# Attention values in runs of eight products, row tiles handed over in halves, and fewer TensorE fillers

## What was changed

The values are issued as one run of eight products (two key tiles of four heads) in every second step, so the loop has seven runs of eight instead of thirteen of four, and the last set follows as two runs of four. The parts of the maxima lie in a tile of 128 columns instead of 32, so that their turn is a product over the whole width of the array. At the entries of both MoEs VectorE writes the normalized rows in two halves of 128 columns with an increment of the semaphore behind each, and each turn waits for its half alone; the output product of the attention is cut by columns into two banks, 128 and 129 wide. Of the fillers, two are left out ahead of the first MoE, one between the halves of the output product, and one behind it.

```diff
--- before.py
+++ after.py
@@ -220,7 +220,7 @@
         q_tables = sb("q_tables", [P, 2, FREQS])
         mx = sb("mx", [P, NH])
         m_rest = sb("m_rest", [P, NH])
-        m_parts = sb("m_parts", [P, MAX_GROUPS, BLOCK], BF16)
+        m_parts = sb("m_parts", [P, MAX_GROUPS, P], BF16)
         recip = sb("recip", [P, NH])
         attn = sb("attn", [P, NH, HD])
         attn_t = sb("attn_t", [P, HALVES, T])
@@ -272,7 +272,7 @@
         G_BANKS, U_BANKS, T_BANKS = (bank[3], bank[4]), (bank[5], bank[6]), (bank[7], bank[1])
         Q_BANKS, QT_BANKS = (bank[7], bank[0]), (bank[4], bank[5], bank[6], bank[3])
         S1_BANKS, S2_BANKS, MT_BANK, O_BANKS = bank[0:3], (bank[4], bank[5], bank[6]), bank[7], (bank[3], bank[3], bank[7], bank[1])
-        MT_BANKS_DVE, OT_BANKS, AT_BANKS, Z_BANK = (bank[7], bank[1], bank[2]), (bank[5], bank[6]), (bank[0], bank[4]), bank[3]
+        MT_BANKS_DVE, OT_BANKS, AT_BANKS, Z_BANKS = (bank[7], bank[1], bank[2]), (bank[5], bank[6]), (bank[0], bank[4]), (bank[3], bank[7])
         YGATE_BANK, K_BANK, V_BANK, Q_MEAN = bank[6], bank[7], bank[4], bank[2][:, D:2 * D]
 
         MOE = {"m0": dict(chunks=CHUNKS0, nr=E + 1, gate=2, features=F0),
@@ -315,7 +315,7 @@
 
         def group_cols(j, part):
 
-            at = part * HG + 2 * GROUP_PAIRS * j % HG
+            at = STACK + part * HG + 2 * GROUP_PAIRS * j % HG
             return slice(at, at + 2 * GROUP_PAIRS)
 
         def rotated_queries(e, ch, half, raw, done):
@@ -450,7 +450,7 @@
                 ch.behind()
                 ch.then(pool.tensor_scalar(ang_part[:, :], turns[:, :], -ROUND, part, ALU.add, ALU.mult))
                 ch.behind()
-                pool.wait_ge(norm["m0"]["xn_ready"], 1)
+                pool.wait_ge(norm["m0"]["xn_ready"], 2)
                 ch.then(pool.tensor_tensor(ang, ang, ang_part[:, :], ALU.subtract),
                         ang_ready if part == TWO_PI_LO else None)
 
@@ -884,8 +884,10 @@
 
 
             ch.behind()
-            ch.then(dve.scalar_tensor_tensor(xn[:, :], y_gated[:, :], m0_mean[:, :], x_in[:, :], ALU.subtract, ALU.add),
-                    norm["m0"]["xn_ready"])
+            for half in range(2):
+                cols = slice(half * P, (half + 1) * P)
+                ch.then(dve.scalar_tensor_tensor(xn[:, cols], y_gated[:, cols], m0_mean[:, :], x_in[:, cols],
+                                                 ALU.subtract, ALU.add), norm["m0"]["xn_ready"])
             norm_stats("m0", xn)
             ch.then(dve.tensor_tensor(xs["m0"][:, :], y_gated[:, :], x_in[:, :], ALU.add))
 
@@ -950,12 +952,13 @@
                 ch.behind()
                 ch.then(dve.tensor_tensor(attn[:, heads, :], o_half[:, :, 0:HD],
                                           recip[:, heads].unsqueeze(2).broadcast_to([P, NH // 2, HD]), ALU.mult), attn_ready)
-            dve.wait_ge(o_ready, 1)
-
-            ch.then(dve.scalar_tensor_tensor(xn[:, :], Z_BANK[:, 0:D], gate[:, 1:2], x_at_b[:, :], ALU.mult, ALU.add),
-                    norm["m1"]["xn_ready"])
+            for half in range(2):
+                cols = slice(half * P, (half + 1) * P)
+                dve.wait_ge(o_ready, half + 1)
+                ch.then(dve.scalar_tensor_tensor(xn[:, cols], Z_BANKS[half][:, 0:P], gate[:, 1:2], x_at_b[:, cols],
+                                                 ALU.mult, ALU.add), norm["m1"]["xn_ready"])
             norm_stats("m1", xn)
-            ch.then(dve.scalar_tensor_tensor(m1_mean[:, :], Z_BANK[:, D:D + 1], gate[:, 1:2], mv_b[:, 0:1], ALU.mult, ALU.add),
+            ch.then(dve.scalar_tensor_tensor(m1_mean[:, :], Z_BANKS[1][:, P:P + 1], gate[:, 1:2], mv_b[:, 0:1], ALU.mult, ALU.add),
                     m1_mean_ready)
             ch.behind()
             ch.then(dve.tensor_scalar(xs["m1"][:, :], xn[:, :], m1_mean[:, :], None, ALU.add))
@@ -971,11 +974,14 @@
 
             def turn(k):
 
-                pe.wait_ge(x_at_ready if k == "at" else norm[k]["xn_ready"], 1)
                 rows = xs["at"] if k == "at" else xn
                 if k == "m0":
                     pe.wait_ge(v_copied, 2)
                 for e in range(HALVES):
+                    if k == "at":
+                        pe.wait_ge(x_at_ready, 1)
+                    else:
+                        pe.wait_ge(norm[k]["xn_ready"], e + 1)
                     pe.transpose(XNT_BANKS[e][:, 0:T], rows[:, e * P:(e + 1) * P], ident_f[:, :]).then_inc(
                         norm[k]["xnt_ready"], 1)
                 keep_warm(2, bank[2] if k == "m1" else bank[3])
@@ -1076,7 +1082,7 @@
                     for t in range(2):
                         last = pe.matmul(K_BANK[:, t * L:(t + 1) * L], w_k[:, t * P:(t + 1) * P], ctx_k, start=True, stop=True)
                     last.then_inc(k_ready, 1)
-            keep_warm(5, bank[0])
+            keep_warm(3, bank[0])
 
             def experts(k):
                 s, n, nr = moe[k], MOE[k]["chunks"], MOE[k]["nr"]
@@ -1173,7 +1179,7 @@
                 if 0 < j <= ROWS_BY_ACT:
                     pe.wait_ge(m_copied, j)
                 to = MT_BANK if j < ROWS_BY_ACT else MT_BANKS_DVE[j - ROWS_BY_ACT]
-                pe.matmul(to[STACK:, 0:T], m_parts[:, j, :], ident_b, start=True, stop=True).then_inc(m_turned_ready, 1)
+                pe.matmul(to[:, 0:T], m_parts[:, j, :], ident_b, start=True, stop=True).then_inc(m_turned_ready, 1)
 
             def scores_less_max(m):
                 j = m // GROUP_PAIRS
@@ -1205,15 +1211,23 @@
                                  start=(g in FIRST_IN_BANK and kt == 0), stop=(g % 2 == 1 and kt == 1),
                                  skip_group_check=True)
 
-            def values(g, turn):
-
-                pe.wait_ge(exp_done, 2 * g + (1 + turn if g == SETS - 1 else 2))
+            def values(g):
+
+                pe.wait_ge(exp_done, 2 * g + 2)
                 if g == 0:
                     pe.wait_ge(q_copied, 8)
-                for s, kt in [(2 * turn + s, kt) for kt in range(2) for s in range(2)] if g == SETS - 1 else [
-                        (s, turn) for s in range(4)]:
-                    last = head_values(g, s, kt)
-                if turn:
+                for kt in range(2):
+                    for s in range(4):
+                        last = head_values(g, s, kt)
+                last.then_inc(pv_done, 1)
+
+            def last_values(pair):
+
+                pe.wait_ge(exp_done, PAIRS - 1 + pair)
+                for kt in range(2):
+                    for s in range(2):
+                        last = head_values(SETS - 1, 2 * pair + s, kt)
+                if pair:
                     last.then_inc(pv_done, 1)
 
             def rows_turned(r):
@@ -1236,9 +1250,11 @@
             def out_product(half):
                 pe.wait_ge(attn_copied, half + 1)
                 pe.wait_ge(wout_centred, 1)
-                last = pe.matmul(Z_BANK[:, 0:D + 1], attn_t[:, half, :], w_out[:, half, :], start=(half == 0), stop=(half == 1))
-                if half:
-                    last.then_inc(o_ready, 1)
+                for cols, to in ((slice(0, P), Z_BANKS[0]), (slice(P, D + 1), Z_BANKS[1])):
+                    last = pe.matmul(to[:, 0:cols.stop - cols.start], attn_t[:, half, :], w_out[:, half, cols],
+                                     start=(half == 0), stop=(half == 1))
+                    if half:
+                        last.then_inc(o_ready, 1)
 
             for i in range(3):
                 queries(i)
@@ -1253,21 +1269,20 @@
                     queries(QUERIES_AT[step])
                 if 0 <= step - LAG_EXP < PAIRS:
                     scores_less_max(step - LAG_EXP)
-                if step >= LAG_VALUES:
-                    values((step - LAG_VALUES) // 2, (step - LAG_VALUES) % 2)
+                if step >= LAG_VALUES and (step - LAG_VALUES) % 2 == 0:
+                    values((step - LAG_VALUES) // 2)
             for r in range(2):
                 rows_turned(r)
-            for v in range(PAIRS + LAG_EXP - LAG_VALUES, PAIRS):
-                values(v // 2, v % 2)
+            for pair in range(2):
+                last_values(pair)
             rows_turned(2)
             attn_turn(0)
             rows_turned(3)
             out_product(0)
-            keep_warm(1, bank[2])
             attn_turn(1)
             keep_warm(1, bank[2])
             out_product(1)
-            keep_warm(3, bank[2])
+            keep_warm(2, bank[2])
 
             turn("m1")
             experts("m1")
```

## What the kernel has to compute

```python
x = x + tanh(g_xattn[0]) * ssm(ctx_1024, layernorm(x), ...)          # a selective scan, gated by silu(z)
x = x + tanh(g_ffn[0]) * moe0(layernorm(x), ...)                     # 8 experts of 176, top 2, plus a shared one of 704
x = x + tanh(g_xattn[1]) * attention(layernorm(x), ctx_1024, pos)    # below
x = x + tanh(g_ffn[1]) * moe1(layernorm(x), ...)                     # 8 experts of 176, top 2

def attention(x, ctx, pos):          # 32 heads of 8 features, 256 keys
    q = rope((x @ Wq).reshape(b, n, 32, 8), pos)
    k, v = split(ctx @ Wkv); k = rope(k, pos)
    w = softmax(einsum("bqhd,bkhd->bhqk", q, k) / sqrt(8))
    return einsum("bhqk,bkhd->bqhd", w, v).reshape(b, n, 256) @ Wout + bout
```

## Where the time went without the edit

| | |
|---|---|
| time, median of 3 | 114.72 us (114.36 to 124.86) |
| the profiled execution | 114.1 us; span 110.7 to 111.5 us by core |
| granted TensorE clock by core | 0.985 to 1.000 |
| PE busy | 97.3 us (87%) |
| DVE busy | 72.7 us (65%) |
| ACT busy | 71.2 us (64%) |
| POOL busy | 40.1 us (36%) |

### Its profile

The page is one execution under the profiler, slowest core; times in us unless marked ns, Lnnn a source line. Parts: engine busy times, 40 slices in busy tenths (PEclk is TensorE's granted clock), DMA queues, the critical chain, the costliest instruction groups (busy, mean ns, idle before and its releaser), DMA issues.

```text
span 111.3 us, 2038 instructions; the slowest of 8 cores (110.7 to 111.5 us)
## 1 busy us (share of the span) xinstructions
PE 97.3 (87%) x707; PEld 62.8 (56%) x707; DVE 72.7 (65%) x171; ACT 71.2 (64%) x148; POOL 40.1 (36%) x73
## 2 busy tenths in 40 slices
PE   5968668789558899999999998899999999999990
PEld 2424426349437745666769754546665545667870
DVE  1295999999999796995531148499787424933201
ACT  4188968997876246698759630799998727233310
POOL 7322239999997958000000005466510000000000
DMA  2989999999999998101348660000000000000001
GB/s 64 237 226 302 290 301 319 326 315 318 306 361 343 319 327 321 52 6 48 93 112 171 153 130 3 6 0 0 6 0 6 0 0 0 3 0 0 0 0 47
DMA packets 5689, 15.33 MB, mean 138 GB/s; under 512 B 848, under 2 KB 2512, under 8 KB 5584
## 3 DMA queue, kind: packets, MB, share of 16 engines
q1 hardware_dynamic: 5680, 15.21, 45.4%
HBM read 14.69 MB, written 0.52 MB: 137 GB/s over the span
## 4 chain that ended last, share of the span: by engine, by line
PE 56%; DVE 23%; ACT 7%; issue 6%; DMA 3%; POOL 1%; SPq 0%; DVEq 0%; POOLq 0%
PE bank L1098 22%; PE bank L1121 11%; DVE room L777 11%; PE bank L1203 5%; DMA early<-in_x_batch 3%; DVE room L762 3%; PE bank L1193 3%; PE bank L1111 3%; PE bank L1164 3%; PE bank L970 2%; PE bank L1059 2%; ACT room L644 2%; PE bank L1154 2%; ACT room L650 2%; PE bank L1239 1%
## 5 line engine op out<-in xcount | busy, mean ns | idle before, releaser
L1098 PE MATMUL bank<-w_gu,xnt 128*128 128x384 f32 (+4 forms) x80 | 25.2, 461 | 0.0
L1098 PEld LDWEIGHTS bank<-w_gu,xnt 128*128 128x128 f32 x80 | 14.7, 189 | 8.2 <-issue 0.8
L970 PE MATMUL bank<-warm 128*128 128x512 bf16 x65 | 17.7, 402 | 1.2 <-DVE mean_of L698 1.2
L777 DVE TENSOR_TENSOR_SCAN room<-bank,room 128x512 f32<-128x512 f32 x16 | 18.2, 1202 | 0.1
L876 DVE SCALAR_TENSOR_TENSOR moe_room<-moe_room,weight,bank 128x176 f32<-128x176 f32 (+9 forms) x25 | 7.7, 357 | 12.5 <-ACT moe_room L593 12.5
L541 ACT ACTIVATE bank<-delta,a_col 128x255 f32<-128x255 f32 x32 | 13.6, 464 | 3.4 <-DVE room L777 2.4
L1121 PE MATMUL bank<-w_down,moe_room 128*128 128x256 f32 (+1 forms) x56 | 13.6, 381 | 0.0
L1059 PE MATMUL bank<-ident_f,room 128*128 128x128 f32 x64 | 9.0, 286 | 5.0 <-POOL room L427 5.0
L418 POOL TENSOR_TENSOR room<-du,b_wide 128x1024 f32<-128x1024 f32 x5 | 11.8, 2361 | 2.3 <-DVE du L752 2.3
L593 ACT ACTIVATE moe_room<-bank,rstd_m 128x384 f32<-128x384 f32 (+2 forms) x10 | 5.5, 555 | 10.3 <-PE bank L1098 10.3
L912 DVE TENSOR_REDUCE mx<-bank 128x2 f32<-128x512 f32 x16 | 10.0, 684 | 2.5 <-PE bank L1164 2.4
(11 more groups left out here) (182 smaller groups left out, 144.7 us busy)
## 6 DMA issues: line engine op xcount, KB each, us to landing
w_gu<-in_gu SPq DMA_DIRECT2D x6, 768.0 KB, 16.0
w_down<-in_down SPq DMA_DIRECT2D x8, 384.0 KB, 15.8
k_stack<-scratch SPq DMA_DIRECT2D x8, 192.0 KB
w_gu<-in_gu SPq DMA_DIRECT2D x1, 777.0 KB, 9.2
w_gu<-in_gu SPq DMA_DIRECT2D x1, 776.0 KB, 16.6
kvs<-in_kv SPq DMA_DIRECT2D x1, 514.0 KB, 6.6
w_down<-in_down SPq DMA_DIRECT2D x2, 256.0 KB, 18.1
w_gu<-in_gu SPq DMA_DIRECT2D x1, 512.0 KB, 16.5
```

Source lines behind the costliest of these rows:

```text
L777: ch.then(dve.tensor_tensor_scan(states[:, g % 3, j, :, :].rearrange("p e l -> p (e l)"), DA_BANKS[n % 3][:, :], dbu(g)[:, j, :, :].rearra ...
L970: pe.matmul(spare[:, 0:FILL], warm[:, 0:P], warm[:, 0:FILL], start=True, stop=True)
L1098: last = pe.matmul(banks[c % 2][:, 0:cols.stop - cols.start], xnt[:, e, :], w[:, e, cols], start=(e == 0), stop=(e == 1))
```

## Measured

Change in run time: -1.1%.

| | before | after |
|---|---|---|
| time, median | 114.62 us (4 runs, 114.36 to 124.86) | 113.27 us (4 runs, 112.21 to 113.58) |
| ratio without the 124.86, with its interval | | 0.9885 [0.9838, 0.9932] |
| span of the slowest core in the profile | 111.5 us | 111.0 us |
| granted TensorE clock by core | 0.985 to 1.000 | 0.983 to 1.000 |

The change saves about 1.3 us. The spans tell less than that, since the first loads landed 0.8 us later on the core shown of after (its first scan operation starts at 16.62 us instead of 15.80 us). So the stages are measured from a mark behind the loads: the start of `y_gated`, the gated output of the scan. From there to the start of the last write, `x_out`, every core of the profile before took 69.8 us and every core of after 68.6 us.

The account below looks back on a forecast made before the run. TensorE was taken to set the pace from attention step 11, ScalarE after the change. Attention -0.8, second MoE entry about -0.2 and up to -0.1, first entry -0.1 us: -1.2 of 114.6, so 113.4 us, between 112.7 and 114.4 us.

Parts of the forecast that it names:

- the price of a round trip: Attention from step 11: TensorE going from bf16 into value products and back costs about 0.13 plus 0.1 us, counted as 0.24 us.
- what comes through in the attention: Attention: of 1.4 us TensorE time saved, 0.8 us shortens the path, 0.4 us before the last exponential's end, 0.4 us behind.
- the first 0.4 us: Attention loop: the last exponential comes about 0.4 us earlier, found by walking TensorE and ScalarE to the end.
- the rest of 1.4 us: Attention loop: two TensorE steps fall from 1.87 to about 1.6 us, ScalarE then leads at 1.72 us, so not all shortens the path.
- the entry into the second MoE: Output product (0.70 us) and row write (0.48 us) overlap in halves, about -0.2 us; the missing filler gives up to -0.1 us.
- the missing filler: Second MoE's entry: leaving out the filler gives up to -0.1 us.
- the entry into the first MoE: Two half writes take as long as the whole one and only the first turn moves ahead: -0.1 us.
- the halves take as long as the whole: First MoE's entry: two half writes of the rows take as long as the one whole write.
- the fillers carried nothing: First MoE's entry: fillers ended before the rows were ready, so leaving two out is worth nothing.
- the fall of the clock: MoE entry: fewer fillers lower the clock, doubling 5.35 us of products, about 118.8 us; held unlikely, slower by over 2% 0.04.

## Review

### Why the prediction was right, and where its steps missed

The prediction was 113.4 us, by -0.8 us in the attention, -0.3 us at the second MoE's entry and -0.1 us at the first one's; 113.27 us were measured. The main cause of the gain is the runs of eight value products. In the kernel before with them alone, the way from the scan's gated output to the last write fell from 69.80 to 68.81 us, 0.99 of the 1.17 us that the whole change brings; in the kernel after with the runs of four put back it was 69.59 us.

**Right: the price of a round trip.** The prediction priced the way into the narrow value products and back at 0.24 us. Two late steps fell from 1.42 to 1.18 us, by exactly that, when one of their two round trips went. The data type is not needed to explain it. Right behind float32 value products a bf16 product as narrow as they are (the turn of the maxima in the kernel before) took 0.06 us, and the same product over the whole width (in the kernel after) 0.16 us. The two score products (bf16, 96 rows of weights, 256 columns) show it too: in the chain of the changed kernel (start us, us, what) they take 0.22 us behind the bf16 scores less the maximum,

```profile
77.53 0.23 PE bank L1199 x4
77.76 0.22 PE bank L1170 x2
```

but behind the twelve narrow bf16 products that turn the queries

```profile
73.40 0.34 PE bank L1160 x12
73.74 0.32 PE bank L1170 x2
```

they take 0.32 us. What costs is the change between products 32 columns wide and products over the whole array; this is read from rows, as no run changed a product's width alone. The Trainium skill, "TensorEngine Tiling (Array Packing)", section "Key Properties", says that changing the tiling mode, unlike going to another tile of the same mode, drains TensorE; by that rule fewer alternations must pay, and the trace agrees, with 0.24 us for a way out and back here.

**Right in kind, mis-sized: what comes through in the attention.** The prediction had six saved round trips, 1.4 us of TensorE, of which 0.8 us would shorten the path: 0.4 us up to the last exponential and 0.4 us behind it. Measured were 1.02 us in the attention, 0.99 us of them by the runs of eight. From the query tables to the end of the last exponential it took 20.35 us instead of 21.10 us, 0.75 us less. The mis-sized term is the first 0.4 us. The only price of ScalarE that the prediction gives is 1.72 us for two exponentials and a copy of maxima rows. In the late steps no copies are left on ScalarE, two exponentials take 1.08 to 1.11 us, and TensorE's 1.18 us are longer, so there the saved round trips come through whole. What follows the last exponential got 0.27 us shorter (3.03 to 2.76 us) and not 0.4 us; the last run of four values, started early now, waits about 0.2 us for that exponential.

**Right: the rest of 1.4 us is lost to ScalarE.** Seven useless products of 0.107 us each, 0.75 us, one put ahead of the values in every second step, lengthened the attention by 0.66 us in the kernel before and by 0.21 us in the kernel after. In the early value steps two steps of TensorE went from 1.87 to 1.70 to 1.75 us and stopped at ScalarE's 1.72 us (two exponentials and one copy); there the useless product is free. In the last steps of the loop it costs its full 0.11 us, so TensorE still leads there. ScalarE itself ran without a gap in the early steps before the change too: what TensorE gains there shows only later, when ScalarE no longer has to wait.

**Wrong: the entry into the second MoE.** 0.2 us were expected of the halves and up to 0.1 us of the missing filler. The entry got 0.13 us shorter, and the MoE behind it gave back 0.05 us (15.68 to 15.73 us). The failed step is that a write in halves costs VectorE what the whole costs: two halves took 0.61 us, the whole 0.48 us, and the statistics, `m_mean` and TensorE's first product wait for both. So 0.13 of the 0.22 us by which the write starts earlier were paid back at once. The filler between the halves of the output product hid almost whole behind VectorE's division: the two halves stood 1.39 us apart before and 1.35 us after.

**About right: the entry into the first MoE.** The time to the first product did not fall (2.12 to 2.15 us), for the same reason, two halves at 0.61 us instead of 0.49 us. But its first 16 records took 5.26 us instead of 5.35 us; the copy of the first transposed half starts 1.56 us behind `y_gated` instead of 1.62 us. Together with the rest of that MoE this gives 0.07 us; 0.1 us was forecast, by a step ("the halves take as long as the whole") that was wrong.

**Right as far as shown: the fillers carried nothing.** Leaving them out was forecast to bring nothing at the first entry, with the fall of the clock as the way to about 118.8 us. In the profile after, the granted clock is 0.983 to 1.000 by core, as before, and with the four fillers alone left out of the kernel before it was 1.00 from 35 to 45 us, across that entry. That run's own time, 124.21 us beside 123.75 us, was taken with the clock at 0.81 later on, and does not settle what the fillers cost or bring.

That the sum hit is luck, as the errors cancelled: the attention brought 0.2 us more than forecast, the second entry with the MoE behind it 0.2 us less.

### What to carry to other kernels

Where a loop alternates between products on a narrow strip of TensorE's array and products over its whole width, group the narrow ones as far as the dependencies allow: each way out and back cost 0.24 us here, about as much as four more value products. Before counting the sum, look up what the next engine needs for the same steps, stage by stage, since a loop can be led by different engines at its two ends; a few useless products put in are a cheap test of who leads. Cutting an operation of VectorE in two costs a fixed part more (0.13 us here), and pays only if what ends the path can start with the first half.

### What the runs showed of the hardware that was not expected

- A product's width and not its data type went with the cost of the switch: 0.06 us for a narrow bf16 product right behind narrow float32 ones, 0.16 us for the same product over the whole width; 0.32 us for two wide bf16 products behind narrow bf16 ones, 0.22 us behind wide ones. Widening the one product that follows the narrow ones moved these 0.1 us and saved nothing: two late steps took 1.18 us with either.
- Cutting a float32 operation of VectorE of 256 columns into two of 128 made it 0.61 us instead of 0.48 us, although neighbours overlap; the second half still ended only 0.09 us earlier against the start of the product that feeds it (1.13 instead of 1.22 us).
